# A transformer block on eight cores: both parts of two weights on GpSimd, three units in other banks, one unit earlier, fewer warm-up matmuls

## The chip, the cores and the metric

The kernel runs on the 8 cores of one Trainium2 chip. Each core does the same program on its own 128 rows of the output and nothing passes between cores. A core has TensorE (PE in the rows; PEld is its weight load), VectorE (DVE), ScalarE (ACT), GpSimd (POOL) and SyncE (SP, which here issues all transfers). The metric is the device time of the slowest core in microseconds, as the median of several runs. Half a per cent of it is 0.39 us.

## What is computed

The input x is 2 batches of 512 rows of 128. In short:

```
n  = layernorm(x)
h1 = layernorm(n) * (1 + scale1) + shift1            # scale, shift = cond @ norm1_w + norm1_b
r1 = mha(h1, h1) + n                                 # 16 heads of 64, 512 keys
h2 = layernorm(r1) * (1 + scale2) + shift2
r2 = mha(h2, context) + r1                           # 32 keys
h3 = layernorm(r2) * (1 + scale3) + shift3
x1 = x + r2 + (a * gelu(gate)) @ ff_w2 + ff_b2       # a, gate = h3 @ ff_w1 + ff_b1
t  = layernorm(x1)
x1 + layernorm(t + relu(t @ w1 + b1) @ w2 + b2) * gamma + beta
```

Everything is float32. Keys and values of the first attention are needed for all 512 rows of a batch, so each core computes h1, K and V for 512 rows, and queries for its own 128.

## The kernel before

The program is written per engine, by hand: what stands in each engine's block runs in that order, and semaphores join them. Nothing is moved by a scheduler.

**Start.** SyncE issues the transfers in one row: x in two parts, `early` (bias columns and the first modulation's weights), then wq0, wk0, wv0, wq1, wk1, wv1 (256 KB each), `context`, `cross`, `spread` (vectors spread over the partitions), `outs` and the weights of the later stages. TensorE begins with `keep_clock` (L673), matmuls of 512 columns on constants whose results nobody reads. The dictionary WARM (L34) says how many stand at each of eight places: 13 ahead of the first modulation (L681), 2 behind it, 3 behind each of the two pairs of transposes of the normed x (L819).

**Split weights.** A float32 product is made of three products of rounded parts: high by high, high by low, low by high. h1 is split by VectorE (L482 the high part, L484 the low part). For wk and wv of the first half, ScalarE makes the high part (`high_weights`, L342) and GpSimd the low part (`low_weights`, L287); of the second half GpSimd makes both (L299, L302). wk0 is split in two pieces of 256 columns: the first serves keys 0 and 1, the second keys 2 and 3.

**Units.** A unit is one PSUM bank of 512 columns: Q0, Q1 (queries of 8 heads), K0 to K7 (keys of a pair of heads; three products each at L697), V0 to V7 (values of 128 rows and 8 heads; L723 to L726), C and CT (keys and values of the context, and their transposes). UNITS gives their order, `unit_bank` their bank, out of u_ps, o_ps, t_ps0 and t_ps1. A unit waits until the unit before it in the same bank has been read. K and Q units are read twice, by ScalarE (high part, L351 and L353) and then by VectorE (low part, L494 and L497). V units are read once, by ScalarE for those in BY_ACT (V0, V2, V7; L349) or by VectorE (L500).

**Attention.** The eight pairs of heads go in four groups of two. `scores(p)` (L752) writes two banks of s_ps, VectorE takes the row maximum of each (L517), ScalarE the exponential with its sum (L360), TensorE transposes the result (L776) into t_ps0 and t_ps1, ScalarE copies it out (L368), and TensorE multiplies it by V (L799). Banks of s_ps are used again by the scores two pairs on, which wait for the exponentials. Between the eight transposes of a group stand the units of BETWEEN_TURNS (L53). GpSimd spreads the inverted sums (L321), which TensorE transposes (L785) and VectorE multiplies in (L532). `add_y` (L810) adds each pair's part of the output projection to y_ps; the first norm behind it takes its statistics from y_ps (L441).

The order of the units in the first group matters most: Q0, K0 to K3, scores of pairs 0 and 1, V0 to V3, scores of pairs 2 and 3, then the first transposes. The first transposes take over t_ps0 and t_ps1 from V2 and V3.

Of the kernel before, what the change touches and what calls it, by code (L numbers as in the profile page):

```python
# [26 lines left out]
HALF = INNER // 2  # L27
# [6 lines left out]
WARM = {"inputs": 13, "first norm": 2, "h1": 3, "queries": 3, "h2": 3, "softmax": 3, "third norm": 6, "expert's norm": 6}  # L34
# [14 lines left out]
         ("C", 0), ("V", 6), ("CT", 0), ("V", 7)]  # L49
# [5 lines left out]
                 3: [("C", 0), ("V", 6), ("CT", 0), ("V", 7)]}  # L55
# [21 lines left out]
def two_tiles(k):  # L77
    return slice(2 * k * P, 2 * (k + 1) * P)
# [6 lines left out]
def block_program(nc, a, out):  # L85
    with ExitStack() as ctx:
# [8 lines left out]
        def sem(name):  # L95
# [68 lines left out]
        unit_bank.update({("Q", 0): u_ps, ("K", 0): t_ps[1], ("K", 1): o_ps, ("K", 2): t_ps[0], ("K", 3): t_ps[1],  # L164
                          ("V", 0): u_ps, ("V", 1): o_ps, ("V", 2): t_ps[0], ("V", 3): t_ps[1]})
# [105 lines left out]
        def _(pool):  # L271
# [12 lines left out]
            def low_weights(hi_done, count, lo, w, hi, done, j, columns=slice(0, HALF)):  # L284

                pool.wait_ge(hi_done, count)
                nc.gpsimd.tensor_tensor(lo[:, j, columns], w[:, columns], hi[:, j, columns].bitcast(F32), ALU.subtract).then_inc(done, 1)  # L287
# [7 lines left out]
            for k in range(2):  # L295
                low_weights(wk_hi, k + 1, wklo, wk[:, 0, :], wkhi, wk_lo, 0, two_tiles(k))
            low_weights(wv_hi, 1, wvlo, wv[:, 0, :], wvhi, wv_lo, 0)
            pool.wait_ge(wk_in[1], 16)
            nc.gpsimd.tensor_copy(wkhi[:, 1, :], wk[:, 1, :]).then_inc(wk_hi, 1)  # L299
            low_weights(wk_hi, 3, wklo, wk[:, 1, :], wkhi, wk_lo, 1)  # L300
            pool.wait_ge(wv_in[1], 16)
            nc.gpsimd.tensor_copy(wvhi[:, 1, :], wv[:, 1, :]).then_inc(wv_hi, 1)  # L302
            low_weights(wv_hi, 2, wvlo, wv[:, 1, :], wvhi, wv_lo, 1)
# [31 lines left out]
        def _(act):  # L335
# [3 lines left out]

            def high_weights(landed, hi, w, done, j, columns=slice(0, HALF)):  # L340
                act.wait_ge(landed, 16)
                nc.scalar.copy(hi[:, j, columns], w[:, j, columns]).then_inc(done, 1)  # L342

# [31 lines left out]
            for k in range(2):  # L375
                high_weights(wk_in[0], wkhi, wk, wk_hi, 0, two_tiles(k))
# [3 lines left out]
            high_weights(wv_in[0], wvhi, wv, wv_hi, 0)  # L380
# [8 lines left out]
            for g in range(1, GROUPS):  # L389
# [10 lines left out]
                if g < 3:  # L400
                    high_unit(units[2])
                read_turned(other - 2, 1)
                if g == 3:
                    high_unit(units[3])
# [32 lines left out]
        def _(dve):  # L437
# [124 lines left out]
            row_max(0, 0)  # L562
            row_max(0, 1)
            read_unit(("K", 2))
            row_max(1, 0)
            row_max(1, 1)
            read_unit(("K", 3))
            for g in range(1, GROUPS):
# [4 lines left out]
                if g == 1:  # L573
                    read_unit(("V", 1))
                row_max(lead, 1)
                if g == 1:
                    read_unit(("V", 3))
# [5 lines left out]
                read_unit(units[2])  # L583
                if g == 2:
                    read_unit(units[3])
# [82 lines left out]
        def _(pe):  # L668
# [87 lines left out]
            def turn_probs(p, h):  # L756
                head = 2 * p + h
                bank = probs_bank(p, h)
                if p == 0:

                    pe.wait_ge(*was_read((("V", 2), ("V", 3))[h]))
# [108 lines left out]
            add_y(PAIRS - 2)  # L870
            add_y(PAIRS - 1).then_inc(y_done, 1)
# [118 lines left out]
```

## Time and profile before

| what | us |
|---|---|
| median of 3 runs (lowest, highest) | 77.34 (77.08, 77.34) |
| the profiled execution, its own time | 77.31 |
| its span on the slowest core, core 3 | 75.5 |
| span on the other cores | 74.2 to 74.7 |
| TensorE busy on core 3 | 66.5 (88%) |
| VectorE, ScalarE, GpSimd busy | 44.4, 35.7, 16.7 |

The span runs from the first to the last instruction of a core; 1.8 us of the execution's time lie outside it. The rows name an instruction by engine, line, operation, and what it writes and reads. An entry such as "0.81 PE L676 ... x3" is three instructions in a row that take 0.81 us together. Matmuls overlap, so the distance from one start to the next says more of their cost than the length of one.

### The profile page before, as it was taken

Reading aid. Unit: us, or ns where it says so; the run is one execution under the profiler, and the core shown is the slowest. Engines: PE = TensorE matmul, PEld = TensorE weight load, DVE = VectorE, ACT = ScalarE, POOL = GpSimd, SP = SyncE. Lnnn points to the kernel's source line nnn. Section 1 sums busy time; section 2 is a strip of 40 time slices with the busy share of each in tenths; the row PEclk is TensorE's granted clock in tenths of the full one; section 3 lists DMA queues with packets and bytes.
Section 4 is the critical chain, followed back from the end, with each engine's and each line's share of the span. In section 5 each row is a group of like instructions: output and inputs, shape, how many; then the busy total and the mean of one; then the engine's idle time right before and its main releaser. Section 6 shows DMA issues by size and latency. Waiting matters only on the chain.

```text
span 75.5 us, 1388 instructions; the slowest of 8 cores (74.2 to 75.5 us)
## 1 busy us (share of the span) xinstructions
PE 66.5 (88%) x494; PEld 48.6 (64%) x494; DVE 44.4 (59%) x121; ACT 35.7 (47%) x79; POOL 16.7 (22%) x32
## 2 busy tenths in 40 slices
PE   5999998995979999999999959999999795996900
PEld 2337665573549885887838769998967472973900
DVE  0382757296299566597398933724739845365360
ACT  6100749489194995959563696300034560600300
POOL 3070091999950001000020002000300302005020
PEclk9999999999999999999999999999999999999998
DMA  0968999999995000000000000000000000000001
GB/s 5 183 171 256 277 289 362 344 379 308 338 340 208 36 0 4 0 0 13 0 0 0 0 0 0 9 0 0 0 0 0 0 9 0 0 0 0 0 0 35
DMA packets 2310, 6.73 MB, mean 89 GB/s; under 512 B 256, under 2 KB 768, under 8 KB 2048
## 3 DMA queue, kind: packets, MB, share of 16 engines
q1 hardware_dynamic: 2304, 6.65, 28.7%
q8 instruction: 4, 0.07, 0.3%
q14 instruction: 2, 0.02, 0.1%
HBM read 6.58 MB, written 0.07 MB: 88 GB/s over the span
## 4 chain that ended last, share of the span: by engine, by line
PE 70%; DVE 16%; issue 6%; POOL 3%; ACT 2%; POOLq 1%
PE s_ps L676 10%; PE t_ps L776 8%; PE t_ps L799 8%; PE s_ps L752 7%; DVE negmax L517 5%; PE s_ps L810 3%; PE u_ps L697 3%; PE t_ps L697 3%; DVE Klo L494 3%; PE s_ps L799 3%; PE s_ps L876 2%; DVE V L500 2%; POOL rstd L281 1%; PE o_ps L906 1%; PE s_ps L776 1%
## 5 line engine op out<-in xcount | busy, mean ns | idle before, releaser
L360 ACT ACTIVATE prob<-s_ps,negmax 128x512 f32<-128x512 f32 x16 | 10.9, 695 | 5.2 <-DVE negmax L517 5.2
L517 DVE TENSOR_REDUCE negmax<-s_ps 128x1 f32<-128x512 f32 x16 | 10.5, 680 | 4.5 <-PE s_ps L752 4.5
L676 PE MATMUL s_ps<-const-bfloat16-1.0 128*128 128x512 bf16 x36 | 11.7, 471 | 0.8 <-PEq L979 0.8
L368 ACT COPY PT<-t_ps 128x512 f32<-128x512 f32 x13 | 7.6, 586 | 3.8 <-PE t_ps L776 3.7
L776 PE MATMUL t_ps<-ident,prob 128*128 128x128 f32 x56 | 8.5, 277 | 0.7 <-DVE V L500 0.7
L776 PEld LDWEIGHTS t_ps<-ident,prob 128*128 128x128 f32 x56 | 6.4, 140 | 3.4 <-issue 1.9
L281 POOL TENSOR_TENSOR rstd<-veps,half 128x1 f32<-128x1 f32 (+1 forms) x6 | 3.6, 602 | 20.8 <-DVE veps L448 20.7
L676 PEld LDWEIGHTS s_ps<-const-bfloat16-1.0 128*128 128x128 bf16 x36 | 4.0, 117 | 5.3 <-issue 3.9
L321 POOL COPY rsum<-inverse 128x256 f32<-128x256 f32 x4 | 1.6, 400 | 24.1 <-DVE inverse L523 24.1
L799 PE MATMUL t_ps<-PT,V 128*64 128x128 f32 x96 | 5.9, 276 | 0.8 <-ACT V L349 0.8
L799 PEld LDWEIGHTS t_ps<-PT,V 128*64 128x64 f32 x96 | 5.2, 137 | 1.7 <-ACT PT L368 1.2
L287 POOL TENSOR_TENSOR wklo<-wk,wkhi 128x256 fp32r<-128x256 f32 (+1 forms) x3 | 3.0, 1013 | 4.0 <-ACT wkhi L342 3.9
L373 ACT ACTIVATE h1T<-s_ps,mod 128x256 f32<-128x256 f32 x2 | 1.1, 564 | 5.8 <-PE s_ps L819 5.8
L532 DVE TENSOR_TENSOR OT<-t_ps,rows 128x128 f32<-128x128 f32 x6 | 1.8, 292 | 3.4 <-PE t_ps L799 3.4
L752 PE MATMUL s_ps<-Khi,Qhi 64*128 64x512 f32 x16 | 3.7, 455 | 0.0
L412 ACT ACTIVATE A<-s_ps 128x512 f32<-128x512 f32 x1 | 0.6, 597 | 6.6 <-PE s_ps L876 6.6
L494 DVE TENSOR_TENSOR Klo<-u_ps,Khi 128x512 fp32r<-128x512 f32 x4 | 2.8, 688 | 1.5 <-ACT Khi L351 1.5
L360 ACT ACTIVATION_READ_ACCUMULATOR prob<-s_ps,negmax 128x1 f32 x16 | 3.3, 209 | 0.0
L752 PE MATMUL s_ps<-Klo,Qhi 64*128 64x512 f32 x16 | 3.2, 392 | 0.0
L752 PE MATMUL s_ps<-Khi,Qlo 64*128 64x512 f32 x16 | 3.2, 390 | 0.0
L287 POOL TENSOR_TENSOR wvlo<-wv,wvhi 128x512 fp32r<-128x512 f32 x2 | 2.6, 1284 | 1.9 <-ACT wvhi L342 1.8
L441 DVE BATCH_NORM_STATS2 stats<-x 128x6 f32<-128x128 f32 x4 | 1.0, 282 | 3.1 <-DMA x<-in_all 3.1
(195 smaller groups left out, 141.4 us busy)
## 6 DMA issues: line engine op xcount, KB each, us to landing
context<-in_all SPq DMA_DIRECT2D x1, 1040.0 KB, 10.8
outs<-in_all SPq DMA_DIRECT2D x1, 1024.0 KB, 16.0
cross<-in_all SPq DMA_DIRECT2D x1, 768.0 KB, 12.0
ffn<-in_all SPq DMA_DIRECT2D x1, 768.0 KB, 17.7
wq<-in_all SPq DMA_DIRECT2D x2, 256.0 KB, 6.8
wk<-in_all SPq DMA_DIRECT2D x2, 256.0 KB, 7.1
wv<-in_all SPq DMA_DIRECT2D x2, 256.0 KB, 8.5
fw<-in_all SPq DMA_DIRECT2D x1, 512.0 KB, 16.6
```

Source lines behind the costliest of these rows:

```text
L281: nc.gpsimd.tensor_tensor(rstd[:, slot:slot + count], veps[:, slot:slot + count], half[:, 0:count], ALU.pow).then_inc(rstd_done, 1)
L287: nc.gpsimd.tensor_tensor(lo[:, j, columns], w[:, columns], hi[:, j, columns].bitcast(F32), ALU.subtract).then_inc(done, 1)
L360: nc.scalar.activation(prob[:, head % 8, :], s_ps[bank], ACT.Exp, bias=negmax[:, head:head + 1], accum_out=psumr[:, head:head + 1]).then_i ...
L368: nc.scalar.copy(PT[:, slot, :, :], probs_bank(p, h)[:, :].rearrange("p (c q) -> p c q", c=QT)).then_inc(p_read, 1)
L494: nc.vector.tensor_tensor(Klo[:, i, :], ps[:, :], Khi[:, i, :].bitcast(F32), ALU.subtract).then_inc(unit_read, 1)
L517: nc.vector.tensor_reduce(negmax[:, head:head + 1], s_ps[2 * (p % 2) + h], AX_X, ALU.max, negate=True).then_inc(maxed, 1)
L676: mm(bank[:, :], ones[:, 0:P], ones, start=True, stop=True)
L697: return mm(unit_bank["K", i][:, :], (wkhi, wklo, wkhi)[k][:, i // 4, key_columns(i)], (h1hi, h1hi, h1lo)[k][:, :], start=(k == 0), stop=( ...
L752: last = mm(s_ps[2 * (p % 2) + h], q[r, p, :], key[r, p, :], start=(k == 0), stop=(k == 2))
L776: last = nc.tensor.transpose(bank[:, c * P:(c + 1) * P], prob[:, head % 8, c * P:(c + 1) * P], ident[:, :])
L799: last = mm(out_bank(p)[h * DH:(h + 1) * DH, 0:P], V[:, c, (2 * p + h) * DH:(2 * p + h + 1) * DH], PT[:, 2 * (p % 2) + h, c, :], start=(c ...
L810: return mm(y_ps[:, 0:D], OT[:, p, :], outs[:, 0, p, :], start=False, stop=(p == PAIRS - 1))
```

## The change

GpSimd now makes both parts of both halves of wk and wv, through one function `split_weights`; ScalarE's `high_weights` is gone. K3 moves from t_ps1 to u_ps, V0 from u_ps to t_ps1, V3 from t_ps1 to u_ps, so the first transposes take t_ps0 and t_ps1 over from V2 and V0. VectorE reads K2 and K3 ahead of the first four maxima, and V1 and V3 right behind them. In the third group V6, C, V7, CT stand where C, V6, CT, V7 stood: V7 goes two places up, C and CT one place down and into the other bank. The second modulation goes from ahead of y to between its last two parts, and in the expert the matmul that adds the residual goes behind the four of the first layer. Warm-up matmuls: 10, 1, 2, 1 where 13, 2, 3, 3 stood. The transfers and their queue stay as they were.

```diff
-WARM = {"inputs": 13, "first norm": 2, "h1": 3, "queries": 3, "h2": 3, "softmax": 3, "third norm": 6, "expert's norm": 6}
+WARM = {"inputs": 10, "first norm": 1, "h1": 2, "queries": 1, "h2": 3, "softmax": 3, "third norm": 6, "expert's norm": 6}
...
-                 3: [("C", 0), ("V", 6), ("CT", 0), ("V", 7)]}
+                 3: [("V", 6), ("C", 0), ("V", 7), ("CT", 0)]}
...
-        unit_bank.update({("Q", 0): u_ps, ("K", 0): t_ps[1], ("K", 1): o_ps, ("K", 2): t_ps[0], ("K", 3): t_ps[1],
-                          ("V", 0): u_ps, ("V", 1): o_ps, ("V", 2): t_ps[0], ("V", 3): t_ps[1]})
+        unit_bank.update({("Q", 0): u_ps, ("K", 0): t_ps[1], ("K", 1): o_ps, ("K", 2): t_ps[0], ("K", 3): u_ps,
+                          ("V", 0): t_ps[1], ("V", 1): o_ps, ("V", 2): t_ps[0], ("V", 3): u_ps})
...
-            def low_weights(hi_done, count, lo, w, hi, done, j, columns=slice(0, HALF)):
-
+            def split_weights(landed, count, hi, lo, w, hi_done, lo_done, j, columns=slice(0, HALF)):
+
+                pool.wait_ge(landed, 16)
+                nc.gpsimd.tensor_copy(hi[:, j, columns], w[:, j, columns]).then_inc(hi_done, 1)
                 pool.wait_ge(hi_done, count)
-                nc.gpsimd.tensor_tensor(lo[:, j, columns], w[:, columns], hi[:, j, columns].bitcast(F32), ALU.subtract).then_inc(done, 1)
+                nc.gpsimd.tensor_tensor(lo[:, j, columns], w[:, j, columns], hi[:, j, columns].bitcast(F32), ALU.subtract).then_inc(lo_done, 1)
...
-            for k in range(2):
-                high_weights(wk_in[0], wkhi, wk, wk_hi, 0, two_tiles(k))
             high_unit(("Q", 0))
             high_unit(("K", 0))
             high_unit(("K", 1))
-            high_weights(wv_in[0], wvhi, wv, wv_hi, 0)
...
-                if g < 3:
-                    high_unit(units[2])
+                high_unit(units[2])
                 read_turned(other - 2, 1)
-                if g == 3:
-                    high_unit(units[3])
...
-            row_max(0, 0)
-            row_max(0, 1)
             read_unit(("K", 2))
-            row_max(1, 0)
-            row_max(1, 1)
             read_unit(("K", 3))
+            for p in (0, 1):
+                for h in range(2):
+                    row_max(p, h)
+            read_unit(("V", 1))
+            read_unit(("V", 3))
...
-                    pe.wait_ge(*was_read((("V", 2), ("V", 3))[h]))
+                    pe.wait_ge(*was_read((("V", 2), ("V", 0))[h]))
...
-            pe.wait_ge(cross_in, 16)
-            pe.wait_ge(*was_read(("V", 7)))
-            modulation(1).then_inc(mod_ps, 1)
             for p in range(PAIRS - 2):
                 add_y(p)
             spread_sums(3)
             for p in (PAIRS - 2, PAIRS - 1):
                 times_v(p)
             add_y(PAIRS - 2)
+            pe.wait_ge(cross_in, 16)
+            pe.wait_ge(*was_read(("CT", 0)))
+            modulation(1).then_inc(mod_ps, 1)
             add_y(PAIRS - 1).then_inc(y_done, 1)
...
-            residual(edown_ps, tgtb, tgtb_done)
             pe.wait_ge(tgtT_done, 1)
             for c in range(FFC):
                 mm(eup_ps[c][:, 0:P], ew1[:, c * P:(c + 1) * P], tgtT[:, :], start=True, stop=True).then_inc(eup_done, 1)
+            residual(edown_ps, tgtb, tgtb_done)
```

GpSimd, from the two reciprocal roots of the norms to the zeroing of two tiles. Before:

```order
L281 TENSOR_TENSOR rstd<-veps,half 128x2 x2
L287 TENSOR_TENSOR wklo<-wk,wkhi 128x256 x2
L287 TENSOR_TENSOR wvlo<-wv,wvhi 128x512
L299 CAST wkhi<-wk 128x512
L287 TENSOR_TENSOR wklo<-wk,wkhi 128x512
L302 CAST wvhi<-wv 128x512
L287 TENSOR_TENSOR wvlo<-wv,wvhi 128x512
L304 MEMSET bdK 128x512
```

GpSimd at the same place, after:

```order
L281 TENSOR_TENSOR rstd<-veps,half 128x2 x2
L287 CAST wkhi<-wk 128x256
L289 TENSOR_TENSOR wklo<-wk,wkhi 128x256
L287 CAST wkhi<-wk 128x256
L289 TENSOR_TENSOR wklo<-wk,wkhi 128x256
L287 CAST wvhi<-wv 128x512
L289 TENSOR_TENSOR wvlo<-wv,wvhi 128x512
L287 CAST wkhi<-wk 128x512
L289 TENSOR_TENSOR wklo<-wk,wkhi 128x512
L287 CAST wvhi<-wv 128x512
L289 TENSOR_TENSOR wvlo<-wv,wvhi 128x512
L302 MEMSET bdK 128x512
```

Three casts, of 256, 256 and 512 columns, have come to GpSimd, each right ahead of the subtraction that uses it; ScalarE has lost the same three.

VectorE, from the low part of the first queries to that of K4 (Klo is the low part of a key unit, negmax a row maximum). Before:

```order
L497 SCALAR_TENSOR_TENSOR Qlo<-u_ps,Qhi 128x512
L494 TENSOR_TENSOR Klo<-t_ps,Khi 128x512
L494 TENSOR_TENSOR Klo<-o_ps,Khi 128x512
L517 TENSOR_REDUCE negmax<-s_ps 128x1 x2
L494 TENSOR_TENSOR Klo<-t_ps,Khi 128x512
L517 TENSOR_REDUCE negmax<-s_ps 128x1 x2
L494 TENSOR_TENSOR Klo<-t_ps,Khi 128x512
L517 TENSOR_REDUCE negmax<-s_ps 128x1
L523 RECIPROCAL inverse<-psumr 128x4
L500 COPY V<-o_ps 128x512
L517 TENSOR_REDUCE negmax<-s_ps 128x1
L500 COPY V<-t_ps 128x512
```

VectorE at the same place, after:

```order
L484 SCALAR_TENSOR_TENSOR Qlo<-u_ps,Qhi 128x512
L481 TENSOR_TENSOR Klo<-t_ps,Khi 128x512
L481 TENSOR_TENSOR Klo<-o_ps,Khi 128x512
L481 TENSOR_TENSOR Klo<-t_ps,Khi 128x512
L481 TENSOR_TENSOR Klo<-u_ps,Khi 128x512
L504 TENSOR_REDUCE negmax<-s_ps 128x1 x4
L487 COPY V<-o_ps 128x512
L487 COPY V<-u_ps 128x512
L504 TENSOR_REDUCE negmax<-s_ps 128x1
L510 RECIPROCAL inverse<-psumr 128x4
L504 TENSOR_REDUCE negmax<-s_ps 128x1 x2
```

The low parts of K2 and K3 come two and four maxima earlier, and V1 and V3 are read ahead of the maximum of pair 2 and not behind it.

## Rows read from the trace of the kernel before

**Rows 1.** The page: the chain that ended last, shares of the span by engine.

```profile
PE 70%; DVE 16%; issue 6%; POOL 3%; ACT 2%; POOLq 1%
```

**Rows 2.** Span and clock of the cores: two of the eight.

```profile
core 2: 74.7 us, clock 0.990
core 3: 75.5 us, clock 0.996
```

**Rows 3.** Timeline of core 3: start, length, engine, line, operation, tiles, how many.

```profile
0.76 5.71 PE L676 MATMUL s_ps<-const-bfloat16-1.0 128*128 128x512 bf16 x13 [0.76 <-PEq L979]
...
6.26 0.69 PE L681 MATMUL o_ps<-early 128*128 128x1 f32 x4
...
10.54 0.50 PE L697 MATMUL t_ps<-h1hi,wklo 128*128 128x512 f32 x1
```

**Rows 4.** Timeline of TensorE on core 5: the same matmuls.

```profile
5.24 0.58 PE L681 MATMUL o_ps<-early 128*128 128x1 f32 x4 [0.17 <-DMA early<-in_all]
```

**Rows 5.** Tile wk, core 3: shortest, median, longest ns, first and last start.

```profile
L287 POOL TENSOR_TENSOR wklo<-wk,wkhi x3: 735/1016/1289, 9.5 to 14.9; 128x256 fp32r<-128x256 f32 x2, 128x512 fp32r<-128x512 f32 x1
L258 SPq DMA_DIRECT2D wk<-in_all x2: 429/429/429, 2.6 to 4.0; - x2
...
L299 POOL CAST wkhi<-wk x1: 616/616/616, 14.2 to 14.2; 128x512 fp32r<-128x512 f32 x1
...
DMA to landing us min/median/max: 5.5/7.1/8.6
```

**Rows 6.** Timeline of core 3: VectorE splits the second half of h1.

```profile
9.47 0.43 DVE L484 TENSOR_TENSOR h1lo<-h1T,h1hi 128x256 fp32r<-128x256 f32 x1
```

**Rows 7.** Tile spread, core 3: its issue and its landing.

```profile
L262 SPq DMA_DIRECT2D spread<-in_spread x1: 758/758/758, 6.3 to 6.3; - x1
...
DMA to landing us min/median/max: 13.5/13.5/13.5
```

**Rows 8.** Timeline of core 3: the end of GpSimd's first stretch.

```profile
20.54 0.46 POOL L314 TENSOR_TENSOR xnb<-xn,spread 128x128 f32<-128x128 f32 x1
...
21.35 0.40 POOL L321 COPY rsum<-inverse 128x256 f32<-128x256 f32 x1
...
24.21 0.38 PE L785 MATMUL s_ps<-ident,rsum 128*128 128x128 f32 x2
```

**Rows 9.** Timeline of core 3: TensorE's waits; brackets give idle time and releaser.

```profile
12.68 0.50 PE L697 MATMUL t_ps<-h1hi,wkhi 128*128 128x512 f32 x1 [0.26 <-DVE Klo L494]
...
17.13 0.40 PE L726 MATMUL t_ps<-wvlo,h1hi 128*128 128x512 f32 x1
...
18.32 0.51 PE L723 MATMUL t_ps<-wvhi,h1hi 128*128 128x512 f32 x1 [0.79 <-DVE Klo L494]
...
22.82 0.65 PE L776 MATMUL t_ps<-ident,prob 128*128 128x128 f32 x4 [0.66 <-DVE V L500]
```

**Rows 10.** Timeline of core 3: the first two maxima and the fourth exponential.

```profile
14.58 1.29 DVE L517 TENSOR_REDUCE negmax<-s_ps 128x1 f32<-128x512 f32 x2 [1.36 <-PE s_ps L752]
...
17.98 0.70 ACT L360 ACTIVATE prob<-s_ps,negmax 128x512 f32<-128x512 f32 x1
```

**Rows 11.** Timeline of core 3: V7 is read, and V is multiplied in.

```profile
43.46 0.59 ACT L349 COPY V<-o_ps 128x512 f32<-128x512 f32 x1
...
44.19 1.97 PE L799 MATMUL t_ps<-PT,V 128*64 128x128 f32 x32 [0.77 <-ACT V L349]
```

**Rows 12.** Timeline of core 3: the second modulation, and the end of y.

```profile
47.89 0.50 PE L681 MATMUL o_ps<-early,cross 128*128 128x1 f32 x4
...
48.26 0.47 PE L815 MATMUL s_ps<-xnb,ident 128*128 128x128 f32 x2
...
52.11 0.95 PE L810 MATMUL s_ps<-outs,OT 128*128 128x128 f32 x4
```

**Rows 13.** Timeline of core 3: the expert at the end.

```profile
69.30 0.29 DVE L649 COPY tgtT<-t_ps 128x128 f32<-128x128 f32 x1 [0.42 <-PE t_ps L819]
...
69.78 0.83 PE L932 MATMUL s_ps<-tgtT,ffn 128*128 128x128 f32 x6
```

More of the change, by code:

```diff
@@ L48 @@
          ("K", 6), ("V", 4), ("K", 7), ("V", 5),
-         ("C", 0), ("V", 6), ("CT", 0), ("V", 7)]
+         ("V", 6), ("C", 0), ("V", 7), ("CT", 0)]
 GROUPS = PAIRS // 2
@@ L295, in _ @@
             for k in range(2):
[L296 to L303, printed above, removed]
+                split_weights(wk_in[0], k + 1, wkhi, wklo, wk, wk_hi, wk_lo, 0, two_tiles(k))
+            split_weights(wv_in[0], 1, wvhi, wvlo, wv, wv_hi, wv_lo, 0)
+            split_weights(wk_in[1], 3, wkhi, wklo, wk, wk_hi, wk_lo, 1)
+            split_weights(wv_in[1], 2, wvhi, wvlo, wv, wv_hi, wv_lo, 1)
             nc.gpsimd.memset(bdK[:, :, :, :], 0.0).then_inc(zero_set, 1)
@@ L338, in _ @@
             nc.scalar.activation(warm[:, 0:1], half[:, 0:1], ACT.Exp)
-            def high_weights(landed, hi, w, done, j, columns=slice(0, HALF)):
-                act.wait_ge(landed, 16)
-                nc.scalar.copy(hi[:, j, columns], w[:, j, columns]).then_inc(done, 1)
             def high_unit(unit):
@@ L572, in _ @@
                 invert_sums(g - 1)
-                if g == 1:
-                    read_unit(("V", 1))
                 row_max(lead, 1)
-                if g == 1:
-                    read_unit(("V", 3))
                 row_max(other, 0)
@@ L582, in _ @@
                 read_sums(g - 1)
-                read_unit(units[2])
-                if g == 2:
+                if g < 3:
+                    read_unit(units[2])
+                if g > 1:
                     read_unit(units[3])
```

## Prediction, made blind

> **What bounds the kernel now.** I read the page first. TensorE has 70% of the chain that ended last [rows 1], so a microsecond counts where TensorE either works or waits. The spans of the cores come next: core 3 is 0.8 us longer than core 2 [rows 2]. The timeline of the start tells why. On core 3 the 13 warm-up matmuls run from 0.76 to 6.26, which is 0.42 us each and the 1.2 GHz level for 512 columns [rows 3]. On core 5 L681 stands at 5.24, and there its short wait ended with the landing of `early` [rows 4], so a part of the 13 ran at 2.4 GHz. The granted clock of the spans is 0.99 to 1.00 on either [rows 2] and does not show this. Since the metric is the slowest core, I count on core 3. My mark is M, the start of K0's second product, the first to need a low part of wk. M is 10.54 [rows 3].
>
> Behind M I look for TensorE's waits. There are three in the first group: 0.26 us for the low part of K0, 0.79 for the low part of K3, 0.66 for the read of V3 [rows 9]. A bracket understates a wait, because the end of a matmul is modelled: from 17.13 to 18.32 TensorE starts nothing, while 0.23 is the usual distance, which makes 0.96 for a bracket of 0.79 [rows 9]. I add 0.16 to each. The third group has one more, 0.77 in brackets, for ScalarE's read of V7 [rows 11]. GpSimd sits idle until ScalarE has made the high part of wk, and its work for the sums ends at 21.75, long before TensorE takes them at 24.21 [rows 8].
>
> **The change part by part, on core 3.** The sum starts from the profiled execution, 77.31 us, which is 0.03 under the median, so I use no correction.
>
> *Start.* Ten warm-ups at 0.42 end near 5.0. `early` had landed by 5.24 on core 5 [rows 4], so L681 can start at some 5.3 to 5.6 where it started at 6.26 [rows 3], and four fewer warm-ups stand behind it. TensorE would reach K about 1.3 us earlier. GpSimd does not allow all of it. wk0 is issued at 2.6 and lands 5.5 us later, at 8.1 [rows 5]. Then come a cast of 256 columns and a subtraction of 256 columns. The trace has no such cast; one of 512 takes 0.616 [rows 5], so it lies between 0.31 (half) and 0.62 (no shorter), and I take 0.40, nearer to the half, since the subtraction goes from 1.29 at 512 columns to 0.735 at 256 [rows 5]. The subtraction takes 0.735 or 1.016 [rows 5], and 0.1 goes to each handover. M is then 8.1 + 0.1 + 0.40 + 0.1 + 0.74 + 0.05 = 9.5 at best and 8.1 + 0.1 + 0.62 + 0.1 + 1.02 + 0.05 = 10.0 at worst.
>
> The slower of the two subtractions, 1.016, is the one that began at 9.47, together with VectorE's L484 [rows 6], whose inputs are both in SBUF. The Trainium skill, page "SBUF — State Buffer", section "Who interferes with whom", says that a VectorE instruction with two SBUF inputs contends with a GpSimd instruction that reads SBUF, and that whoever comes first holds the port while the other waits in full. By that rule the casts too would run into L482 and L484 and M would be near 10.0; without it, 9.5. The sum below hangs on neither, for this reason: `spread` is issued at 6.3 and lands 13.5 us later, at 19.8 [rows 7]. xnb, xf and the first spread sums wait for it in one row and take 1.2 us (20.54 to 21.75, [rows 8]), so they end at 21.1. TensorE wants those sums 11.4 us behind M (24.21 less 10.54, less the 2.28 below). With M at 9.6 that is 21.0: it waits a little, and all goes on as if M were 9.8. Gain 10.54 - 9.8 = **0.74**, bounds 0.5 and 0.8.
>
> *K3 in u_ps.* K3 now waits for Q0's read and no more for K0's. Q0 is read before M + 0.6 and K3 starts at M + 1.7, so the 0.26 + 0.16 = 0.42 goes. Its low part in turn needs GpSimd's second subtraction, done about 1.3 us behind the first; K2's second product stands at M + 1.26. That may cost 0.1.
>
> *V3 and the first transposes.* VectorE reads K2 and K3 ahead of the maxima, so K3's low part is ready at about M + 4.0 and V3, reached at M + 6.3, finds u_ps free: 0.79 + 0.16 = 0.95 goes. The price is that the first maximum starts at M + 3.9; before, it was M + 4.04 (14.58), so it is none. The fourth exponential came 3.4 us behind the first maximum [rows 10], and will end at M + 8.0, where scores(3) could start at M + 7.9: new wait 0.1. The second transpose no longer waits for V3's read, 0.66 + 0.16 = 0.82, since its bank now comes from V0, which ScalarE has read by M + 6. What K4 writes comes from V3 and is read by M + 7.6, ahead of K4 at M + 9.3. In sum 0.42 + 0.95 + 0.82 = 2.19; each restart behind a wait costs 0.1 (three are gone) and the new waits cost 0.2: gain **2.28**, bounds 1.6 and 2.5. ScalarE has lost 0.7 + 0.6 us of casts; nothing of it lies on the path once GpSimd makes them.
>
> *V7 two places up.* Behind V7's last product stand now one set of transposes and CT, 0.44 us each, and ScalarE's read takes 0.59 [rows 11] with 0.45 to start. So 0.77 + 0.16 = 0.93 shrinks to nothing or 0.1. C and CT need VectorE's reads of the other bank, which come 0.5 us ahead of their use. Gain **0.95** with the restart, bounds 0.6 and 1.05.
>
> *Second modulation.* It took 0.37 (47.89 to 48.26, [rows 12]) on TensorE. Behind y's seventh part TensorE waited anyway: four matmul passes that need 0.45 took 0.8 [rows 12]. There it hides except for a little, but VectorE's two small instructions for it now come right ahead of the norm's statistics. Gain **0.18**, bounds 0 and 0.3.
>
> *Residual in the expert.* It ran in the wait for tgtT, which ends at 69.59; the first layer began at 69.78 [rows 13] and can now at 69.64, but the residual's 0.22 + 0.1 comes behind it, where nothing waits. Loss **0.13**, bounds 0 and 0.2.
>
> 77.31 - 0.74 - 2.28 - 0.95 - 0.18 + 0.13 = **73.3 us**. The bounds add to 72.7 and 74.8 if all fall on one side.
>
> **Rivals.** *B, a clock that rises later.* Core 3's TensorE went from 1.2 to 2.4 GHz only about when its 13 matmuls ended, while other cores went earlier [rows 3, 4]. Now the row of matmuls ends at 5.0, there is a wait for `early`, and thinner work follows. If the level of such a core stays low through the transposes and Q0, their 1.7 us become about twice that. M is then 10.6 and the first term is +0.1 and not -0.74: 77.31 + 0.06 - 3.28 = **74.1 us**. For it speaks that on core 3 the level did not rise while the matmuls still ran; against it that core 5, at L681 1.0 us earlier after as many matmuls [rows 3, 4], had the high level well inside ten of them. In a sentence apart: the Trainium skill, "TensorE: Matmul & The Clock Gate", section "What's actually happening", calls the throttled level the default, which activity releases; the trace agrees in that every core starts at 0.42 us a matmul.
>
> *C, GpSimd falls behind.* It has four instructions where it had two before K2's second product. If each is stretched by 0.28, as the one at 9.47 was [rows 5], and the casts take 0.62, M is 10.2 and K2 waits another 0.7: as if M were 10.9. 77.31 + 0.36 - 3.28 = **74.4 us**. Against it: VectorE's splits of h1 last 1.5 us in all and can't meet four instructions in full.
>
> *D, slower than before.* The same mechanism as B, longer. Each microsecond of TensorE's full-speed work that is done at the low level costs one more. To lose the 3.3 us of B and 0.4 more, the level has to stay low from 6 to about 18 us, through K, the scores and V. At 20 us the time is **78.3**. The trace shows nothing of the kind once work is dense.
>
> *E, the change does other than it says.* The order of the instructions shows each move in its place, so I leave it without a chance of its own.
>
> **Chances.** A (the sum) 0.50, B 0.30, C 0.12, D 0.03, and 0.05 for a time under 72.8. Of this kernel a measurement can tell some 0.5%, 0.39 us. A, B and C are all far beyond it, so faster 0.95, same 0.02, slower 0.03. The range takes in A with its bounds, B and C: 72.8 to 74.9.
>
> **What would show it.** In the changed profile: M between 9.4 and 10.0 on every core (A), or at 10.4 and later on one core with L681 and the transposes at the low level (B), or GpSimd's wk subtractions over 1.0 us each (C). M to the first L785 is 11.4 to 11.6 us, where it was 13.67. No wait of TensorE over 0.3 us up to the second transpose. From the first transposes of the third group to L799 there is no wait on ScalarE's V. The core spans lie within 0.5 us of each other in A. The forecast is wrong if a new wait of over half a microsecond stands between M and the first L799, above all on an exponential or on GpSimd's sums.

## The result, and the profile after

| what | before | after |
|---|---|---|
| median (lowest, highest), 4 runs each on one chip | 77.32 (77.08, 77.34) | 74.19 (74.05, 74.33) |
| the profiled execution, its own time | 77.31 | 74.33 |
| its span on the slowest core | 75.5 (core 3) | 72.6 (core 1) |
| spans of the eight cores | 74.2 to 75.5 | 70.9 to 72.6 |

The ratio is 0.960, its interval 0.957 to 0.963: the kernel is 3.1 us faster. Every execution counts in a median, while the ratios leave out those in the chip's slower state, which any kernel can meet. The 74.19 lies in the range, 0.9 above the number forecast and 0.1 above rival B.

The page of after first: TensorE's share of the chain [rows 1] and its busy share. Then the spans, which [rows 2] showed of two cores.

```profile
PE 65.6 (90%) x487; PEld 49.2 (68%) x487; DVE 45.9 (63%) x121; ACT 34.5 (48%) x76; POOL 18.1 (25%) x35
...
PE 73%; DVE 7%; issue 6%; DMA 5%; POOL 3%; SPq 1%; POOLq 1%
```

```profile
core 1: 72.6 us, clock 0.994
core 2: 71.4 us, clock 1.000
core 3: 70.9 us, clock 1.000
```

VectorE's share of the chain fell from 16% to 7%, as TensorE's waits for its reads are gone. The 5% of DMA are the transfer of `early`, which is on the chain now that TensorE waits for it. But the cores now lie 1.7 us apart, where A wanted 0.5. Four of them are late at M: cores 0, 1, 5, 6 at 10.51 to 10.79, the others at 8.95 to 9.79. So the first thing to read is the start of core 1 and of core 3 (start, length, engine, line, operation, tiles, how many). Lines have moved: L661 are the warm-ups (L676 before), L666 the modulation (L681), L689 Q0, L682 the keys (L697).

```profile
0.76 4.42 PE L661 MATMUL s_ps<-const-bfloat16-1.0 128*128 128x512 bf16 x10 [0.76 <-PEq L964]
...
5.38 0.98 PE L666 MATMUL o_ps<-early 128*128 128x1 f32 x4 [0.19 <-DMA early<-in_all]
...
7.89 0.73 POOL L289 TENSOR_TENSOR wklo<-wk,wkhi 128x256 fp32r<-128x256 f32 x1
...
7.94 0.83 DVE L469 CAST h1hi<-h1T 128x256 fp32r<-128x256 f32 x1 [0.61 <-ACT h1T L366]
...
8.74 1.75 PE L689 MATMUL u_ps<-h1T,wq 128*128 128x128 f32 x8
...
9.10 0.79 POOL L289 TENSOR_TENSOR wklo<-wk,wkhi 128x256 fp32r<-128x256 f32 x1
9.23 0.81 DVE L469 CAST h1hi<-h1T 128x256 fp32r<-128x256 f32 x1
...
10.24 0.48 PE L682 MATMUL t_ps<-h1hi,wkhi 128*128 128x512 f32 x1
...
10.79 0.40 PE L682 MATMUL t_ps<-h1hi,wklo 128*128 128x512 f32 x1
```

```profile
0.76 4.01 PE L661 MATMUL s_ps<-const-bfloat16-1.0 128*128 128x512 bf16 x10 [0.76 <-PEq L964]
5.34 0.58 PE L666 MATMUL o_ps<-early 128*128 128x1 f32 x4 [0.56 <-DMA early<-in_all]
...
7.32 1.05 PE L689 MATMUL u_ps<-h1T,wq 128*128 128x128 f32 x8
8.37 0.47 PE L682 MATMUL t_ps<-h1hi,wkhi 128*128 128x512 f32 x1
```

The two cores reach the modulation within 0.04 us of each other. Then core 3 does Q0's eight passes in 1.05 and core 1 in 1.75: core 1 works at the 1.2 GHz level until about 10 us, though its mean granted clock reads 0.994. On core 1 each of VectorE's two casts of h1 takes 0.8 us beside a subtraction of GpSimd, where [rows 5, 6] came from a trace in which it took 0.3. That is a second thing, which this core alone can't separate from the first: its casts end at 10.04, and K0 starts at 10.24, where Q0's eight passes at the low level let it.

Then the waits that the change was made of. These rows of TensorE on core 1 answer to [rows 9, 11]; L708 to L711 are V, L761 the transposes, L770 the sums, L721 the transposes of C, L784 V multiplied in. The last three rows answer to [rows 12]: the second modulation, L795 for the output projection, and L861, the scores of the second attention. The one row of ScalarE is V7's read.

```profile
12.39 0.39 PE L682 MATMUL u_ps<-h1hi,wkhi 128*128 128x512 f32 x1
...
16.69 0.39 PE L711 MATMUL t_ps<-wvlo,h1hi 128*128 128x512 f32 x1
16.92 0.39 PE L708 MATMUL u_ps<-wvhi,h1hi 128*128 128x512 f32 x1
...
20.71 0.60 PE L761 MATMUL t_ps<-ident,prob 128*128 128x128 f32 x4
21.15 1.06 PE L689 MATMUL o_ps<-h1T,wq 128*128 128x128 f32 x8
22.04 0.38 PE L770 MATMUL s_ps<-ident,rsum 128*128 128x128 f32 x2
...
40.64 0.60 PE L721 MATMUL o_ps<-ident,c 128*128 128x128 f32 x4
41.17 1.97 PE L784 MATMUL t_ps<-PT,V 128*64 128x128 f32 x32
...
48.97 0.50 PE L666 MATMUL o_ps<-early,cross 128*128 128x1 f32 x4
49.34 0.47 PE L795 MATMUL s_ps<-outs,OT 128*128 128x128 f32 x2
49.64 1.90 PE L861 MATMUL s_ps<-bdK,cross 128*128 128x64 f32 x16
```

```profile
40.41 0.59 ACT L342 COPY V<-u_ps 128x512 f32<-128x512 f32 x1
```

No bracket is left on any of them. V3 begins 0.23 behind V2's last product (16.69 to 16.92), where it was 1.19, and V7 has been read 0.2 before it is wanted (41.00 and 41.17).

By stage, in us; "sums" is the first transposes of the inverted sums, "A2" the first scores of the second attention (L876 before, L861 after). The result is the start of VectorE's last instruction.

| stretch | before, core 3 | after, core 1 | change | forecast by A |
|---|---|---|---|---|
| start to M | 10.54 | 10.79 | +0.25 | -0.74 |
| M to sums | 13.67 | 11.25 | -2.42 | -2.28 |
| sums to A2 | 28.69 | 27.60 | -1.09 | -1.13 |
| A2 to result | 20.29 | 20.43 | +0.14 | +0.13 |

They add to -3.12, and the execution's own time fell by 2.98: what follows the result took 0.14 longer. All four stretches but the first are within 0.14 of the forecast.

### The profile page after: what moved, and what is told of

Same layout as the page of the kernel before. It is cut to its first block, busy times and chain, and to the rows that moved or that the text cites. A ratio compares the mean times of both kernels' runs of the same rounds, so it can differ in the third digit from the quotient of the medians.

```text
span 72.6 us, 1374 instructions; the slowest of 8 cores (70.9 to 72.6 us)
## 1 busy us (share of the span) xinstructions
PE 65.6 (90%) x487; PEld 49.2 (68%) x487; DVE 45.9 (63%) x121; ACT 34.5 (48%) x76; POOL 18.1 (25%) x35
## 4 chain that ended last, share of the span: by engine, by line
PE 73%; DVE 7%; issue 6%; DMA 5%; POOL 3%; SPq 1%; POOLq 1%
PE s_ps L737 9%; PE t_ps L761 9%; PE t_ps L784 8%; DMA early<-in_all 5%; PE u_ps L682 5%; PE s_ps L795 3%; PE s_ps L784 3%; PE s_ps L861 2%; PE s_ps L661 2%; PE u_ps L689 2%; PE t_ps L682 2%; PE o_ps L666 2%; POOL rstd L281 2%; PE o_ps L891 1%; PE s_ps L770 1%
## 5 line engine op out<-in xcount | busy, mean ns | idle before, releaser
L504 DVE TENSOR_REDUCE negmax<-s_ps 128x1 f32<-128x512 f32 x16 | 10.4, 678 | 1.4 <-PE s_ps L737 1.4
L661 PE MATMUL s_ps<-const-bfloat16-1.0 128*128 128x512 bf16 x29 | 10.5, 499 | 0.8 <-PEq L964 0.8
L761 PE MATMUL t_ps<-ident,prob 128*128 128x128 f32 x56 | 8.4, 275 | 0.0
L761 PEld LDWEIGHTS t_ps<-ident,prob 128*128 128x128 f32 x56 | 6.5, 141 | 1.9 <-issue 1.1
L661 PEld LDWEIGHTS s_ps<-const-bfloat16-1.0 128*128 128x128 bf16 x29 | 3.5, 125 | 4.3 <-issue 3.1
L784 PE MATMUL t_ps<-PT,V 128*64 128x128 f32 x96 | 5.9, 276 | 0.0
L784 PEld LDWEIGHTS t_ps<-PT,V 128*64 128x64 f32 x96 | 5.2, 137 | 0.7 <-issue 0.7
L481 DVE TENSOR_TENSOR Klo<-u_ps,Khi 128x512 fp32r<-128x512 f32 x5 | 3.5, 692 | 2.4 <-ACT Khi L344 2.4
L344 ACT CAST Khi<-u_ps 128x512 fp32r<-128x512 f32 x5 | 2.9, 587 | 0.5
L737 PEld LDWEIGHTS s_ps<-Khi,Qhi 64*128 64x128 f32 x16 | 1.5, 183 | 2.0 <-issue 1.9
L289 POOL TENSOR_TENSOR wklo<-wk,wkhi 128x256 fp32r<-128x256 f32 (+1 forms) x3 | 2.8, 935 | 0.2
## 6 DMA issues: line engine op xcount, KB each, us to landing
cross<-in_all SPq DMA_DIRECT2D x1, 768.0 KB, 11.6
```

Of the source, the lines that this page charges most:

```text
L289: nc.gpsimd.tensor_tensor(lo[:, j, columns], w[:, j, columns], hi[:, j, columns].bitcast(F32), ALU.subtract).then_inc(lo_done, 1)
L344: nc.scalar.copy(Khi[:, i, :], ps[:, :]).then_inc(unit_hi, 1)
L481: nc.vector.tensor_tensor(Klo[:, i, :], ps[:, :], Khi[:, i, :].bitcast(F32), ALU.subtract).then_inc(unit_read, 1)
L504: nc.vector.tensor_reduce(negmax[:, head:head + 1], s_ps[2 * (p % 2) + h], AX_X, ALU.max, negate=True).then_inc(maxed, 1)
L661: mm(bank[:, :], ones[:, 0:P], ones, start=True, stop=True)
L737: last = mm(s_ps[2 * (p % 2) + h], q[r, p, :], key[r, p, :], start=(k == 0), stop=(k == 2))
```

## The experiments

**Why M is late.** Theory T: ten warm-ups leave some cores at 1.2 GHz through Q0. Rival P: GpSimd's work holds up VectorE's split of h1. The first four kernels ran on one chip (before 77.70, 11 runs). On several of its cores the granted clock was 0.81 for 8 to 15 us, from 14 us or later on, so there I read M and not the later stages.

The first changes only the warm-ups of the kernel before:

```diff
-WARM = {"inputs": 13, "first norm": 2, "h1": 3, "queries": 3, "h2": 3, "softmax": 3, "third norm": 6, "expert's norm": 6}
+WARM = {"inputs": 10, "first norm": 1, "h1": 2, "queries": 1, "h2": 3, "softmax": 3, "third norm": 6, "expert's norm": 6}
```

> The kernel before with the changed one's warm-up counts (10, 1, 2, 1) and nothing else. M is the start of K0's second product (the first with a low part of wk), 10.54 on the slowest core before and 10.79 in the changed kernel. Theory T, the clock: with ten warm-ups some cores stay at 1.2 GHz through Q0, so M on the slowest core is 10.6 to 10.9 and the time 77.3 to 77.7, no faster than before. Rival P, the port: the late M of the changed kernel comes from GpSimd's casts, which hold up VectorE's split of h1; there are none here, so M is 9.7 to 9.9 and the time 76.5 to 76.8.

Measured: 77.91, ratio 1.003 (1.000 to 1.006). Rows of core 4, with the line numbers of before:

```profile
5.41 0.98 PE L681 MATMUL o_ps<-early 128*128 128x1 f32 x4 [0.22 <-DMA early<-in_all]
...
8.76 1.72 PE L704 MATMUL u_ps<-h1T,wq 128*128 128x128 f32 x8
10.24 0.48 PE L697 MATMUL t_ps<-h1hi,wkhi 128*128 128x512 f32 x1
10.55 0.40 PE L697 MATMUL o_ps<-h1hi,wkhi 128*128 128x512 f32 x1
10.79 0.40 PE L697 MATMUL t_ps<-h1hi,wklo 128*128 128x512 f32 x1
```

This is core 1 of after to 0.03 us: the modulation at 5.4, Q0 in 1.7, K0 at 10.24, M at 10.79. ScalarE still makes the high parts here, and VectorE's casts take 0.29 on every core. So the low level alone makes M late, and P is not needed for it. The ratio agrees: no gain from seven warm-ups fewer.

The next three are the changed kernel with 13 warm-ups ahead of the inputs, with the high parts of the first halves of wk and wv back on ScalarE, and with both.

```diff
-WARM = {"inputs": 10, "first norm": 1, "h1": 2, "queries": 1, "h2": 3, "softmax": 3, "third norm": 6, "expert's norm": 6}
+WARM = {"inputs": 13, "first norm": 1, "h1": 2, "queries": 1, "h2": 3, "softmax": 3, "third norm": 6, "expert's norm": 6}
```

> The changed kernel with 13 warm-up matmuls ahead of the first modulation in place of 10; the other counts stay 1, 2, 1. T: more warm-up work is faster. Every core has the 2.4 GHz level by 6.7, M on the slowest core is 9.6 to 10.0 in place of 10.79, the time 73.2 to 73.5 against 74.2. P: GpSimd's casts still meet VectorE's split, so M stays near 10.5 to 10.8 and the time at 74.1 to 74.5.

```diff
+                if j == 1:
+                    pool.wait_ge(landed, 16)
+                    nc.gpsimd.tensor_copy(hi[:, j, columns], w[:, j, columns]).then_inc(hi_done, 1)
...
+            for k in range(2):
+                high_weights(wk_in[0], wkhi, wk, wk_hi, 0, two_tiles(k))
...
+            high_weights(wv_in[0], wvhi, wv, wv_hi, 0)
```

> The changed kernel with ScalarE making the high parts of the first halves of wk and wv again; GpSimd makes the low parts only. T: the cores with the low clock still have Q0 till 10.2, M on the slowest core stays at 10.5 to 10.8, and the time is 74.2 to 74.6 (ScalarE's cast of wv0 comes ahead of the high part of K2 again, up to 0.4). P: VectorE's two casts of h1 take 0.30 each again and not 0.8, M on the slowest core is 10.0 to 10.3.

> Both edits: 13 warm-ups ahead of the first modulation, and the high parts of the first halves on ScalarE. T: M on the slowest core is 9.7 to 10.1 and the time 73.3 to 73.8; against the run with 13 warm-ups and the casts on GpSimd it shows what GpSimd's casts are worth once the clock is up: within 0.4 either way. P: M falls here and in the run with ScalarE's casts alike, by 0.5 or more.

| kernel | median | ratio to before | latest M | VectorE's casts of h1 |
|---|---|---|---|---|
| 13 warm-ups | 75.62 | 0.970 (0.967, 0.972) | 10.33 | 0.29 to 0.80 |
| high parts on ScalarE | 75.79 | none on record | 11.02 | 0.29 on every core |
| both | 75.62 | 0.977 (0.974, 0.979) | 10.38 | 0.29 on every core |

With ten warm-ups M stays late although no cast is held up; with thirteen it falls below 10.4 on every core whoever makes the high parts. On the late cores of "both", K0 to M is 0.95, since the low part then comes late; with GpSimd's casts it is 0.54. What GpSimd saves there, it had cost ahead of it (Q0 to K0 is 1.46 with its casts and 1.02 without). The expected M of 9.6 to 10.1 with thirteen was missed by 0.3: on the latest cores all thirteen run at 1.2 GHz and the modulation stands at 6.26. The times lie 1.2 to 2.1 us above the expected ones on this chip.

**One part alone.** On a second chip (before 77.27, 9 runs) I put each other part into the kernel before. First the banks of K3, V0 and V3 with VectorE's order of reading:

```diff
-        unit_bank.update({("Q", 0): u_ps, ("K", 0): t_ps[1], ("K", 1): o_ps, ("K", 2): t_ps[0], ("K", 3): t_ps[1],
-                          ("V", 0): u_ps, ("V", 1): o_ps, ("V", 2): t_ps[0], ("V", 3): t_ps[1]})
+        unit_bank.update({("Q", 0): u_ps, ("K", 0): t_ps[1], ("K", 1): o_ps, ("K", 2): t_ps[0], ("K", 3): u_ps,
+                          ("V", 0): t_ps[1], ("V", 1): o_ps, ("V", 2): t_ps[0], ("V", 3): u_ps})
...
```

> The kernel before with the banks of K3, V0 and V3 and VectorE's order in the first group alone (K2 and K3 read ahead of the maxima, V1 and V3 right behind them). Theory W: TensorE's three waits of the first group (2.2 us with what brackets leave out) go and nothing takes their place, so the stretch from M (K0's second product) to the first sums (first L785) falls from 13.67 to 11.3 to 11.6 on cores with the full clock, and the time is 0.970 of before. ScalarE's cast of wv0 still stands ahead of K2's high part, which may cost 0.1 to 0.4. Rival: the waits need GpSimd's casts to go, the stretch stays over 12.3, and the time is over 0.980 of before.

Measured: 75.00, ratio 0.972 (0.968 to 0.976). M to the sums is 11.62 to 11.66 on all cores, 2.03 less than before. The three waits of [rows 9] are gone; a small one has come, at scores(3) on core 0:

```profile
18.24 0.40 PE L749 MATMUL s_ps<-Klo,Qhi 64*128 64x512 f32 x2
18.82 0.50 PE L749 MATMUL s_ps<-Khi,Qhi 64*128 64x512 f32 x2 [0.18 <-ACT prob L360]
```

0.57 from start to start is 0.2 more than the 0.37 of after in the same place, and 0.34 more than the 0.23 of before. With these banks the distance is 0.57 to 0.64 on every core where ScalarE makes the casts (here and in the last kernel below), and 0.34 to 0.38 on every core of after and of the later kernels with GpSimd's casts, so this 0.2 is what ScalarE's casts cost. After's late cores take 11.25 in all. Another 0.16 of the difference lies ahead of the first scores, which start 2.37 behind M and not 2.53. That part isn't ScalarE's: after's cores 3, 4 and 7, where M was early, have their first scores 2.70 to 2.73 behind M and take 11.57 to 11.60 in all. It goes with a late M, at which the low parts of wk are ready. So the banks are worth 2.0, and what ScalarE no longer does 0.2, which I had put at nothing.

Then V7 two places up:

```diff
-          ("C", 0), ("V", 6), ("CT", 0), ("V", 7)]
+          ("V", 6), ("C", 0), ("V", 7), ("CT", 0)]
...
```

> The kernel before with the third group's order alone (V6, C, V7, CT and their banks; the second modulation stays ahead of y and waits for CT's read). Theory W: the wait for ScalarE's read of V7 goes, the stretch from the first sums to the first L876 falls from 28.69 to 27.7 to 27.9, and the time is 0.987 to 0.989 of before. Rival: C and CT, one place down, make VectorE's reads the new wait ahead of L799, and the stretch falls by less than 0.4: 0.995 of before or more.

Measured: 76.47, ratio 0.990 (0.988 to 0.992). Sums to A2 is 27.83 to 27.87, 0.84 less than before, with no bracket at V multiplied in. After has 27.60; the other 0.25 stands behind V's product (8.47 to A2, where this kernel and the one before have 8.71). The second modulation is the only thing moved there; no kernel moved it by itself.

Then GpSimd's casts alone:

```diff
-            def low_weights(hi_done, count, lo, w, hi, done, j, columns=slice(0, HALF)):
+            def split_weights(landed, count, hi, lo, w, hi_done, lo_done, j, columns=slice(0, HALF)):
...
+                nc.gpsimd.tensor_copy(hi[:, j, columns], w[:, j, columns]).then_inc(hi_done, 1)
...
-                nc.scalar.copy(hi[:, j, columns], w[:, j, columns]).then_inc(done, 1)
...
```

> The kernel before with the new home of the weights' split alone: GpSimd makes all high and low parts, warm-ups 13, 2, 3, 3. Theory T: on the slowest core M was 10.54 because GpSimd waited for ScalarE; now it is set by TensorE at 10.3 to 10.4 if VectorE's cast of h1 is not held up, and 10.5 to 10.8 if it is (0.8 in place of 0.3, as in the changed kernel). ScalarE's cast of wv0 is gone from ahead of K2's high part, and nothing waits on it. Time 0.996 to 1.003 of before. Rival: the split is what carries the gain, and the time is under 0.990 of before.

Measured: ratio 1.008 (1.002 to 1.013), a little slower, where I had expected 1.003 at most. In the profiled execution the granted clock of cores 2 to 5 was 0.84, so I read core 0 (L695 is Q0, L688 the keys, L473 the cast of h1):

```profile
7.71 0.73 POOL L289 TENSOR_TENSOR wklo<-wk,wkhi 128x256 fp32r<-128x256 f32 x1
...
7.99 0.59 DVE L473 CAST h1hi<-h1T 128x256 fp32r<-128x256 f32 x1 [0.29 <-ACT h1T L367]
...
8.65 1.05 PE L695 MATMUL u_ps<-h1T,wq 128*128 128x128 f32 x8
8.92 0.78 POOL L289 TENSOR_TENSOR wklo<-wk,wkhi 128x256 fp32r<-128x256 f32 x1
9.04 0.81 DVE L473 CAST h1hi<-h1T 128x256 fp32r<-128x256 f32 x1
...
10.00 0.47 PE L688 MATMUL t_ps<-h1hi,wkhi 128*128 128x512 f32 x1 [0.30 <-DVE h1hi L473]
```

Here the clock is high (Q0 in 1.05) and K0 still comes 1.35 behind Q0, where it was 0.81 before: it waits for VectorE's cast. M is 10.54, as in [rows 3]. So P is real too: not what after's late cores need to be late, but enough to take back what earlier low parts of wk give (K0 to M is 0.54 here and 0.74 before). The rows also correct my words in the expectations. What holds VectorE is mostly GpSimd's subtraction (L289). In all 27 casts of h1, over the fourteen profiled kernels, that began inside one, the cast ended 0.15 us behind the subtraction's end, whether it then took 0.34 or 0.86. The 142 casts with nothing of GpSimd's beside them took 0.293 to 0.297.

**A mended version.** Twelve warm-ups, and the residual ahead of the expert's first layer again:

```diff
-WARM = {"inputs": 10, "first norm": 1, "h1": 2, "queries": 1, "h2": 3, "softmax": 3, "third norm": 6, "expert's norm": 6}
+WARM = {"inputs": 12, "first norm": 1, "h1": 2, "queries": 1, "h2": 3, "softmax": 3, "third norm": 6, "expert's norm": 6}
...
+            residual(edown_ps, tgtb, tgtb_done)
...
-            residual(edown_ps, tgtb, tgtb_done)
```

> The changed kernel with 12 warm-up matmuls ahead of the first modulation (others 1, 2, 1) and the expert's residual back ahead of its first layer. Theory T: TensorE works until the first modulation's weights are there, every core has the 2.4 GHz level by Q0, M on the slowest core is 9.6 to 10.2 against 10.5 to 10.8 in the changed kernel, and from the first L861 to the last VectorE instruction it is 20.29 and not 20.43. Against before the ratio is 0.945 to 0.955. Rival: some cores still hold 1.2 GHz until after Q0, M is 10.5 or later on one of them, and only the 0.14 at the end is won: 0.958.

Measured on the second chip: 73.96, ratio 0.960 (0.955 to 0.964), the ratio that the changed kernel had on its chip, and short of the expected 0.945 to 0.955. A2 to the result is 20.29 to 20.30 again, so the 0.14 is back. Seven cores have M at 9.04 to 10.03. Core 7 has 10.65, at the high level:

```profile
8.25 1.05 PE L689 MATMUL u_ps<-h1T,wq 128*128 128x128 f32 x8
...
9.02 0.78 POOL L289 TENSOR_TENSOR wklo<-wk,wkhi 128x256 fp32r<-128x256 f32 x1
9.15 0.81 DVE L469 CAST h1hi<-h1T 128x256 fp32r<-128x256 f32 x1
...
10.10 0.47 PE L682 MATMUL t_ps<-h1hi,wkhi 128*128 128x512 f32 x1 [0.80 <-DVE h1hi L469]
```

The late clock is gone, and P is what makes this core the latest. Over the kernels with twelve or thirteen warm-ups and GpSimd's casts (the first of thirteen, this one and its repeat, and the later one of thirteen), Q0 takes 1.05 on 30 of 32 cores and 1.16 on the other two. On a third chip (before 77.22, 11 runs) four kernels were timed together, six runs each: the changed kernel again, the mended one, the same with thirteen warm-ups, and the mended one with the high parts on ScalarE.

> The changed kernel once more, on the chip of the three kernels beside it, as their yardstick. Two causes can hold M (the start of K0's second product) above 10 us on the latest core: the clock (Q0's eight passes 0.21 us apart, so 1.75 us to K0) or GpSimd's casts that hold up VectorE's splits of h1 (casts of 0.8 us where 0.29 is usual). Expected: ratio to the kernel before 0.960, M 10.5 to 10.8 on the latest core, M to the sums 11.25 there, sums to A2 27.60, A2 to the result 20.43. If the late cores were an accident of one chip, M would be under 10.0 on every core and the ratio 0.951.

> The changed kernel with twelve warm-up matmuls ahead of the inputs in place of ten, and with the residual of the target ahead of the expert's first layer as before. Clock theory: two more warm-ups bring the 2.4 GHz level before Q0 on every core (Q0's passes under 0.15 us), so K0's start is no longer Q0's end on a late core; M falls to 10.0 to 10.3 unless VectorE's casts take 0.8 us there, where it stays at 10.6. Residual theory: A2 to the result is 20.29 and not 20.43. Together 0.4 to 0.6 us under the changed kernel beside it, ratio 0.953 to 0.955. Rival, that only the port decides M: M as in the changed kernel, 10.6, and only the 0.14 of the residual is gained, ratio 0.958.

> As the kernel with twelve warm-ups and the residual moved back, but thirteen warm-ups. If warm-ups only have to reach the end of the wait for the first DMA, each further one costs 0.42 us on the core that runs all of them at 1.2 GHz: L666 at 6.26 there. But the core reaches Q0 at the 2.4 GHz level, so M is bounded by the splits of h1 and the low part of wk: 10.2 to 10.4. Expected within 0.2 us of the kernel with twelve.

> The kernel with twelve warm-ups and the residual moved back, and besides the high parts of the first halves of wk and wv are made by ScalarE as before; GpSimd keeps the second halves. Port theory: with GpSimd idle until its first subtraction, both of VectorE's casts of h1 take 0.29 us on every core, and K0 follows Q0 by 0.8 to 1.0 us everywhere; but ScalarE's casts of 0.7 us and the handover make the low part of wk later, so that K0 to M is 0.7 to 0.95 where it is 0.54. M 9.9 to 10.3 on the latest core. ScalarE's cast of wv lies ahead of V. Expected within 0.3 us of the kernel with GpSimd's casts, either way; clearly faster only if the port alone held the latest core.

| kernel | median (lowest, highest) | ratio to before | latest M |
|---|---|---|---|
| changed, again | 75.29 (74.32, 76.39) | 0.966 (0.962, 0.971) | 11.13 |
| 12 warm-ups, residual ahead | 74.09 (73.71, 74.42) | 0.959 (0.956, 0.962) | 10.61 |
| 13 warm-ups, residual ahead | 74.34 (73.98, 75.40) | 0.961 (0.958, 0.964) | 10.98 |
| 12, residual ahead, ScalarE | 74.24 (73.69, 74.75) | 0.962 (0.957, 0.966) | 10.30 |

The late cores were no accident of one chip: cores 0, 1, 5 and 7 of the changed kernel are late again, with Q0 in 1.33 to 1.92. Core 1 is late in a way of its own:

```profile
0.76 4.01 PE L661 MATMUL s_ps<-const-bfloat16-1.0 128*128 128x512 bf16 x10 [0.76 <-PEq L964]
6.33 0.58 PE L666 MATMUL o_ps<-early 128*128 128x1 f32 x4 [1.56 <-DMA early<-in_all]
...
8.63 1.92 PE L689 MATMUL u_ps<-h1T,wq 128*128 128x128 f32 x8
```

Here the level had risen ahead of the modulation, TensorE waited 1.56 for `early`, and from 7.6 to 11.0 the granted clock is 0.50, the 1.2 GHz level again. The core with M at 11.02 on the first chip did the same behind a wait of 1.80. So in the four kernels with ten warm-ups Q0 takes 1.30 or more on 12 of 32 cores, on ten because the level had not risen yet and on two because it fell back. In the ten kernels with twelve or thirteen it takes at most 1.16 on all 80.

With thirteen, core 7 has M at 10.98, where I had expected 10.4 at most. It is at the high level and its casts take 0.86 and 0.81, so that is P again.

By the ratios the mended kernel is 0.6 us faster than the changed one beside it, with intervals that just touch at 0.962. Of this 0.14 is the residual and about 0.5 the latest M of the profiled executions. The medians lie 1.2 us apart, as three of the six runs of the changed kernel (75.52 to 76.39) are in its median and not in its ratio; no profile shows what held them. Set against the 0.960 that the changed kernel had at first, on another chip, the mended one's 0.959 and 0.960 show no gain.

With the casts on ScalarE the mended kernel has the earliest "latest M" of the four, and every cast of h1 takes 0.29. What is late on that core is neither the clock nor a cast: wk0 landed only at 9.0, and K0 follows Q0 by 2.15. M to the sums is 11.62 or more, where GpSimd's casts have 11.23 at best, on cores with a late M. The ratios, 0.959 and 0.962, can't be told apart. On the first chip they can, 0.970 with GpSimd's casts and 0.977 with ScalarE's, from two executions each and with cores at a clock of 0.81, though both medians are 75.62. In the kernel before, GpSimd's casts alone cost 0.8%. So their share in the change stays open, between nothing and some 0.5 us.

Core 0 of the mended kernel, the slowest of its profile, shows a third bound behind the two. GpSimd waits for `spread` until 21.0, and TensorE for GpSimd's sums:

```profile
21.04 0.45 POOL L312 TENSOR_TENSOR xnb<-xn,spread 128x128 f32<-128x128 f32 x1 [3.01 <-DMA spread<-in_spread]
21.45 0.46 POOL L313 TENSOR_TENSOR xf<-x,spread 128x128 f32<-128x128 f32 x1
21.85 0.40 POOL L319 COPY rsum<-inverse 128x256 f32<-128x256 f32 x1
...
22.40 0.41 PE L770 MATMUL s_ps<-ident,rsum 128*128 128x128 f32 x2 [0.37 <-POOL rsum L319]
```

M to the sums is 11.79 there. TensorE waits for these sums on cores 4 and 5 too, and with thirteen warm-ups on core 3 for 1.14 us, where M to the sums is 12.89. `spread` landed 14.7 us behind its issue, on core 1 of after 11.9. Over all cores of the fourteen profiles, with the same transfers in the same queue, it took 11.6 to 14.7. I tried no kernel with `spread` issued earlier.

## Why the prediction was right or wrong

The sign and the range were right, and the likeliest case was not: B came about, which I had given 0.30 against 0.50 for A. The step that failed is the first term, "Gain 0.74" at the start: M came 0.25 later and not 0.74 earlier. The time of 74.1 that B gives is near the measured one partly by luck, as its M was 0.2 too early and its first group 0.14 too slow. Point by point:

- *The modulation at 5.3 to 5.6.* It stood at 5.38; on that side 0.88 us were gained, as forecast.
- *"TensorE would reach K about 1.3 us earlier."* It reached K0 at 10.24, which is 0.44 later than before (9.80). Core 3 of after, at the high level, reached it at 8.37. On core 1, from the modulation to Q0 it took 3.36, before 2.73; Q0 to K0 1.50, before 0.81. So 1.32 were lost, with the low level, and 0.88 won; K0 to M gave 0.19 back, since the low part was ready. I weighed the clock by core 5 of before, which had risen inside ten warm-ups, but that core is one of seven that did; what counts is the worst of eight. On the latest core [rows 3] had shown the low level to the last of 13 warm-ups, with no gap behind them, and I still gave A the better chance. B named this, and its M of 10.6 was short by 0.2. On the third chip a core also fell back to the low level behind its wait for `early`, which B did not name.
- *GpSimd bounds M (9.5 to 10.0).* Its parts took what I said, 0.40 for the cast and 0.73 to 0.79 for the subtraction, but on core 1 wk0 landed at 7.4 and not 8.1, and the low part was ready before K0 began. On the cores at the high level M was 8.95 to 9.79, so 9.5 was no lower bound: wk0 had landed by 7.7 on all of them. C, GpSimd falling behind, did not happen.
- *The port.* I had let GpSimd's subtraction be slowed by VectorE, as [rows 5, 6] show it. The change turned the pair round: GpSimd now begins first, and VectorE's cast goes from 0.29 to 0.8. The Trainium skill, "SBUF — State Buffer", section "Who interferes with whom", says this of VectorE's two-port modes, which a cast can enter: the first to issue keeps the shared ports for its whole instruction while the other blocks. The 27 casts that end 0.15 behind the subtraction agree. [rows 5, 6] agree less: GpSimd's subtraction lost 0.28 beside a VectorE subtraction of 0.43. I had tied the rule to the wrong one of the two. It did not decide after's time, but it did that of the mended kernel's latest core.
- *First group, 2.28.* It was 2.42: the banks 2.03, 0.2 from ScalarE's missing casts, for which I had counted nothing, and the rest from the late M itself. The bounds, 1.6 and 2.5, held it. The new wait at scores(3) that I put at 0.1 was 0.14 in after and 0.34 in the banks alone.
- *V7, 0.95.* It was 0.84. *Second modulation, 0.18.* It was 0.25. Their sum, 1.13, was 1.09.
- *Residual, 0.13 lost.* The first layer starts 0.13 nearer to A2, and the result comes 0.27 later behind it: 0.14 lost, and back when it is undone.
- *`spread` bounds the sums near 21.1.* In after it landed at 18.0 on the latest core, and TensorE did not wait for the sums there. So the step from 9.6 to 9.8 in the first term rested on a landing that came 1.8 earlier. In the mended kernel it bound, on three cores.
- *D.* Nothing of it came. Its 78.3 doesn't follow from its own price: from 18 to 20 us at the low level one more microsecond of work is lost, which gives 78.7.

## What to carry to other kernels

When the metric is the slowest core, cost a change to a kernel's start on the core that is slowest to raise its clock, and read the level from the distance of equal matmuls, since the mean granted clock read 0.994 on a core whose level rose only at 10 us. Warm-ups ahead of a wait for a transfer can be dear to cut: here three fewer ahead of the modulation won 0.9 us, and the low level behind it lost 1.3 on the latest core. And before work moves to GpSimd, look at what VectorE does at that moment on data in SBUF: of a cast there and a subtraction of GpSimd, the one that starts first can make the other wait to its end.

## What the runs showed of the hardware

- A core can stay at 1.2 GHz until about 10 us although TensorE worked nearly without a pause: ten warm-ups 0.42 apart, a wait of 0.2, then Q0 in 1.75 where 1.05 is usual. With ten warm-ups Q0 took 1.30 or more on 12 of 32 cores, with twelve or thirteen at most 1.16 on 80 of 80. What raised the level in between is not settled: both the number of matmuls and the time at which they ended were changed.
- A level that has risen can fall back: on two cores, TensorE waited 1.56 and 1.80 us for a transfer, worked again for 1.3 and 0.7 us, and then the granted clock was 0.50 for 3.4 us.
- VectorE's cast of 256 columns takes 0.29 us alone and up to 0.86 if it begins inside a GpSimd subtraction; VectorE's own subtraction takes 0.42 alone and 0.83 to 0.92 (38 cases), ending 0.28 behind GpSimd's.
- The same queue with the same transfers landed `spread` between 11.6 and 14.7 us after its issue, over the cores of fourteen profiles.
